# Who makes the exponents, how absolute turns are taken, and in which order ScalarE makes its sines: one change to the preparation of a three-layer tower

## What was changed

The product of abslog with the 37 multipliers moves from VectorE to GpSimd, where it is the first thing behind the wait for the inputs. The absolute turns are made by a bitwise and on the number's bits, with one operand, instead of a maximum of the number and its negative. The two sines of the x2 columns are issued behind the cosines of ar, p1 and p2 and no longer ahead of them, and VectorE waits for six of the table's parts, not eight.

```diff
@@ scalar @@
             sine("ai", both, AC, 1.0)
             sine("p1", im, PC, -1.0)
             sine("p2", re, PC, -1.0)
-            sine("x2", re, XC, -1.0)
-            sine("x2", im, XC, 1.0)
             act.wait_ge(S["turns_ready"], 2)
             cosine("ar", both, AC, 1.0)
             cosine("p1", re, PC, 1.0)
             cosine("p2", im, PC, -1.0)
+            sine("x2", re, XC, -1.0)
+            sine("x2", im, XC, 1.0)
             cosine("x1", both, XC, 1.0)
@@ vector @@
             full = [P, T, JM]
-            V.tensor_tensor(powers, abslog.unsqueeze(2).broadcast_to(full), mults_s.unsqueeze(1).broadcast_to(full),
-                            ALU.mult).then_inc(S["logs_ready"], 1)
             st.link(V.tensor_scalar(ph_k, phase, 1.0 / TWO_PI, MAGIC, ALU.mult, ALU.add))
@@ vector @@
             dve.wait_ge(S["turns_ready"], 1)
-            V.scalar_tensor_tensor(turns_abs, turns, -1.0, turns, ALU.mult, ALU.max).then_inc(S["turns_ready"], 1)
+            V.tensor_scalar(turns_abs.bitcast(I32), turns.bitcast(I32), 0x7FFFFFFF, None, ALU.bitwise_and).then_inc(S["turns_ready"], 1)
@@ vector @@
             dve.wait_ge(S["powers_ready"], 1)
-            dve.wait_ge(S["table_sin"], 8)
+            dve.wait_ge(S["table_sin"], 6)
             times_powers(COLS["ar"][0], 1, AC)
@@ gpsimd @@
+            pool.wait_ge(S["ab_loaded"], 48)
+            full = [P, T, JM]
+            Gp.tensor_tensor(powers, abslog.unsqueeze(2).broadcast_to(full), mults_s.unsqueeze(1).broadcast_to(full),
+                             ALU.mult).then_inc(S["logs_ready"], 1)
             pool.wait_ge(S["gp_ready"], 1)
             pool.wait_ge(S["table_ready"], 7)
```

## The computation

```python
def _L0_tok_ref(A_abslog, A_phase, C, L):      # (64, 64), (64, 64), x: (32, 64, 64, 2), L = 1024
    A = jnp.exp(A_abslog + 1j * A_phase)
    dtA = jnp.log(A)
    Cc = C[..., 0] + 1j * C[..., 1]
    Cc = Cc * (A - 1.0) / dtA
    t = jnp.arange(L, dtype=jnp.float32)
    K = jnp.exp(dtA[:, :, None] * t)
    K = jnp.einsum('chn,hnl->chl', Cc, K)
    return 2.0 * K.real
...
    h = _L0_tok_ref(L0_tok_A_abslog, L0_tok_A_phase, x, 1024)
    h = h + _L0_attn_ref(_layernorm(h, axis=-1), ...)
    h = h + _L0_ffn_ref(_layernorm(h, axis=-1), ...)
```

## Baseline

| what | us |
|---|---|
| time before, median of 3 runs (1140.56 to 1141.27) | 1141.06 |
| the profiled execution's own time | 1142.98 |
| its span | 1141.2 |
| the inputs of the preparation have landed | 3.96 |
| first line of the chain for the turns starts (line 933) | 6.60 |
| turns are there (end of line 940), sines start | 14.29 |
| a sine over 64 x 1024 (line 673), mean of 4 | 1.10 |
| the first y product starts (line 991), four take 2.50 together | 26.88 |
| one mixer chunk between 48 and 65 us / between 69 and 97 us | 5.7 / 4.0 |
| the last mixer sum ends (line 1018) | 100.24 |

### One profiled run, no edit

How to read it: one execution, slowest core, us unless ns; L and a number is a source line. 1 busy time by engine, 2 the same in 40 slices (tenths; PEclk the granted TensorE clock), 3 DMA queues, 4 the chain that set the end, 5 groups by cost and what they waited for, 6 DMA issues and landing times.

```text
span 1141.2 us, 21212 instructions
## 1 busy us (share of the span) xinstructions
PE 1047.2 (92%) x7392; PEld 560.1 (49%) x7392; DVE 841.5 (74%) x1608; ACT 513.2 (45%) x833; POOL 589.0 (52%) x517
## 2 busy tenths in 40 slices
PE   0786859999999999999999999999999994999998
PEld 0574334555555555554555555554545543455453
DVE  8997668687776868677776968677786837776765
ACT  5344474454546354454536354454546443222221
POOL 0554345474757456473756456474646543545441
PEclk9999788999999999999999999999999995999999
DMA  3577360433243242424233241433233076232211
GB/s 99 189 243 278 122 133 20 87 81 90 34 112 52 60 74 77 88 45 116 34 77 56 88 74 50 83 77 84 39 105 62 33 203 258 93 131 91 106 43 74
DMA packets 145436, 110.13 MB, mean 97 GB/s; under 512 B 112496, under 2 KB 131056, under 8 KB 145392
## 3 DMA queue, kind: packets, MB, share of 16 engines
q1 hardware_dynamic: 145392, 109.56, 35.5%
HBM read 51.85 MB, written 31.59 MB: 73 GB/s over the span
## 4 chain that ended last, share of the span: by engine, by line
PE 42%; DVE 24%; POOL 15%; issue 12%; ACT 4%; DMA 1%; SPq 1%; POOLq 0%; DVEq 0%; ACTq 0%
PE bank L451 23%; PE bank L644 13%; POOL s_work L1417 8%; PE bank L442 4%; POOL s_work L1426 4%; DVE s_work L1013 3%; DVE s_work L1168 3%; DVE s_weights L997 2%; POOL s_work L1421 2%; DVE s_work L1138 2%; ACT s_work L781 1%; ACT s_work L799 1%; DVE s_work L1145 1%; DVE s_work L1018 1%; PE bank L531 1%
## 5 line engine op out<-in xcount | busy, mean ns | idle before, releaser
L451 PE MATMUL bank<-s_weights,s_work 128*128 128x512 f16 x3072 | 693.9, 381 | 6.0 <-DVE s_work L1026 5.6
L451 PEld LDWEIGHTS bank<-s_weights,s_work 128*128 128x128 f16 x3072 | 294.1, 98 | 340.9 <-DVE s_work L1026 6.4
L1417 POOL TENSOR_TENSOR s_work<-s_work 128x512 f32<-128x512 f32 x240 | 310.0, 1292 | 100.2 <-ACT s_work L799 88.3
L799 ACT ACTIVATE s_work<-s_work 128x512 f32<-128x512 uint16 x256 | 178.5, 716 | 131.1 <-POOL s_work L1417 74.9
L644 PE MATMUL bank<-s_weights 128*128 128x512 f16 x672 | 147.5, 379 | 0.0
L774 ACT ACTIVATE s_work<-s_work 128x512 f32<-128x512 f32 x64 | 40.4, 631 | 163.7 <-POOL s_work L1421 163.7
L1057 DVE SCALAR_TENSOR_TENSOR s_work<-bank,s_work 64x512 f16<-64x512 f32 x64 | 44.1, 689 | 84.8 <-ACT s_work L745 84.3
L644 PEld LDWEIGHTS bank<-s_weights 128*128 128x128 f16 x672 | 65.7, 98 | 76.1
L1421 POOL TENSOR_TENSOR s_work<-s_work 128x512 f32<-128x512 f32 x64 | 66.7, 1042 | 67.8 <-DVE s_work L1141 67.8
L1168 DVE TENSOR_SCALAR s_work<-s_work 128x512 uint16<-128x512 uint16 x256 | 93.4, 424 | 0.0
L1404 POOL TENSOR_TENSOR s_work<-s_work,s_eps 128x1 f32<-128x1 f32 x16 | 6.0, 373 | 163.1 <-DVE s_work L1036 163.1
(11 more groups left out here) (115 smaller groups left out, 1191.4 us busy)
## 6 DMA issues: line engine op xcount, KB each, us to landing
s_work<-h_scratch SPq DMA_DIRECT2D x48, 512.0 KB, 4.1
s_work<-s_work SPq DMA_DIRECT2D x384, 64.0 KB, 2.2
s_work<-in_w_t SPq DMA_DIRECT2D x32, 512.0 KB, 4.8
h_scratch<-s_work SPq DMA_DIRECT2D x32, 512.0 KB, 2.8
out_h<-s_work SPq DMA_DIRECT2D x16, 512.0 KB, 2.6
wf_scratch<-s_work SPq DMA_DIRECT2D x7, 896.0 KB, 6.1
s_weights<-wf_scratch SPq DMA_DIRECT2D x7, 896.0 KB, 9.2
s_work<-in_c_t SPq DMA_DIRECT2D x16, 128.0 KB, 2.7
```

Source lines behind the costliest of these rows:

```text
L451: last = nc.tensor.matmul(bank[:, :], x[:, xp, k], w(k, wp, half), start=(k == 0 and n == 0), stop=(k == KT - 1 and n == 2))
L799: nc.scalar.activation(dq_term[:, v % 2] if v else dq_w, dq_mask[:, v % 4], ACT.Copy, scale=dq_lut[:, v:v + 1]).then_inc(S["dq_termed"], 1)
L1417: Gp.tensor_tensor(dq_w, dq_w, dq_term[:, v % 2], ALU.add).then_inc(S["dq_sum"], 1)
```

## Measured

The edit hardly moved the run time (-0.42%).

The kernel after takes 1136.43 us (median, 1135.72 to 1136.88), the kernel before 1141.33 us (1140.56 to 1142.26) beside it: ratio 0.9958, 95% interval 0.9948 to 0.9968, so 0.42% faster. All runs told here are fast ones, and their ratio as recorded can differ from the quotient of the two medians by up to 0.0008. That is more than the 4.9 us between the medians, because the profiled execution of before (1142.98 us) lies 1.65 us above the median of its kernel.

A forecast was written before the change was run, and what follows sets the result against it. It took the VectorE-ScalarE chain of the first 27 us and a VectorE-bound mixer as the bound; 2.2 us lost to GpSimd's product, mostly given back, left about 0.5 us more: 1141.5 us, range 1138.3 to 1143.9.

The forecast's parts named there:

- GpSimd's product, put at 4.8 us: Preparation: VectorE's chain probably waits for GpSimd's product, so the turns come near 16.5 us, not 14.29: 2.2 us lost.
- the other two parts of the change would give this back: Preparation: with reordered sines and one-operand absolute turns, VectorE resumes near 19.4 us, not 19.23.
- The forecast sum for the preparation: Preparation: the y products start near 27.4 us, not 26.88; about 0.5 us more, within 0.2%.
- the mixer is bound by VectorE: Mixer behind the first 27 us: VectorE bounds it, so what the preparation's chain gains or loses reaches the end whole.
- the way to a slower time: Mixer: the shift holds four more chunks at 5.7 us instead of 4.0, about 1148 us; slower had chance 0.17.
- the mixer's state could change only by a shift of the preparation: Mixer: the shift might hold four more chunks in the state where GpSimd's and VectorE's instructions collide, about 1148 us.

## Looking back

### Why the prediction was wrong

The main cause of the measured 0.42%: the change took one instruction off VectorE's stream ahead of the mixer. Thereby VectorE no longer stood idle for 0.22 us ahead of its sum for the mixer's chunk 3, its weight split came 0.18 us ahead of GpSimd's next request and not 0.14 us behind it, and four chunks that had taken 4.9 to 5.7 us because the two engines blocked each other took 4.0. The mixer shrank by 5.2 us; the preparation by 0.16 us, beside inputs that landed 0.43 us earlier. It is shown by the kernel before with nothing but one small constant set by GpSimd instead of VectorE, so with one VectorE instruction fewer (and one semaphore more): 0.9957 of the time of before (0.9941 to 0.9973), the same as the change (0.9958). And by the kernel after with one tiny instruction more on VectorE: 1.0000 of the time of before (0.9987 to 1.0013). So the gain is a by-product of the change and not what its three parts were made for.

Point by point:

- That GpSimd's product, put at 4.8 us, would hold up VectorE's chain: right in kind. GpSimd took 4.24 us, VectorE's first instruction of 64 elements took 4.25 us beside it, and the turns came 1.53 us later, counted from the landing of the inputs, where 2.2 us were forecast. The Trainium skill, page "SBUF — State Buffer", section "Who interferes with whom", states that VectorE in a mode that uses two ports, which a `tensor_scalar` can enter, contends with GpSimd, and that whichever issues first holds the shared port pair for the whole instruction while the other fully blocks. The trace agrees in the blocking, with GpSimd first at 3.59 us, VectorE's `tensor_scalar` behind it at 3.63 us, and 4.25 us for that one; in which mode it ran no run here shows.
- That the other two parts of the change would give this back: right. The order of the sines and the absolute turns alone moved the y products forward by 1.66 us; the absolute turns took 1.40 us, as forecast. The forecast sum for the preparation, 0.5 us more, against 0.16 us less measured, was off mostly by GpSimd's product: 4.24 us and not 4.8, since the duration for 512 elements was scaled up in proportion, and 2368 elements cost 1.79 ns each where 512 cost 2.04.
- That the mixer is bound by VectorE and so what the preparation's chain gains or loses reaches the end whole, and nothing else does: this is the step that failed. VectorE does set the mixer's pace, but the step took the mixer behind the preparation as a fixed length. The row of the chunks at 5.7 us was read, and even named as the way to a slower time if more of them fell into it; that the four already there could vanish was not considered, nor what had brought them in. The mixer got 5.2 us shorter, and the time fell by 4.9 us, by a way that the prediction used only with the opposite sign.
- That the mixer's state could change only by a shift of the preparation was also wrong. With GpSimd's product alone the y products came 1.5 us later, and the kernel was still 0.3% faster; with the other two parts alone they came 1.66 us earlier, the collisions stayed, and the kernel was 0.17% faster. The 0.22 us sit at one place of VectorE's stream, at 45.65, 45.19, 45.11 and 43.98 us in the four kernels that have them (the kernel before, the kernel before with one wait added in GpSimd's loop, the kernel after with one tiny VectorE instruction more, and the kernel with the other two parts alone), so they go by the place and not by the time.

Two other explanations fall. The moment at which TensorE comes up to its higher clock does not choose between the two courses: the first two matmuls that took 0.62 us or less, not 1.06, started 3.4 us after TensorE's first one with GpSimd's product alone (no collision), 4.1 us in the kernel before (collision), 5.2 us both with the other parts alone (collision) and with one VectorE instruction fewer (none), and 6.1 us in the kernel after (none). And the gain does not follow from the preparation's end: with a filler instruction of 0.18 us added on VectorE in the kernel after, just ahead of the sum of chunk 3 and long behind the preparation, all of it was gone (1140.97 us, 1.0002 of the time of before).

What stays open is why VectorE stands idle at that place. The trace names nothing that it waited for. Counted among all VectorE's records of the trace, waits included, the sum of chunk 3 has the same number in the four kernels that show it (and in the one with the filler, where it was also late); in the kernels with one instruction fewer the weight split has that number, and it follows on a sum that is still running, where a late start would be covered. That fits, but no run shows what happens there.

### What to carry to other kernels

Before a gain or a loss ahead of a loop is carried to the end, look whether the loop's turns are all equally long in the trace; if some take 5.7 us and others 4.0, find what brings the loop into the slow course and what brings it out, for a shift of 0.2 us can be worth more than the change itself. When a change moves an instruction from one engine to another, test it against a kernel that only adds or removes an idle instruction on that engine: here that alone was worth all of it. A loop in which VectorE's two-operand SBUF work and GpSimd's products are ordered by 0.15 us of luck should get a fixed order, and a single wait is not enough for that: added once, it moved the collision one chunk on (1.0003). Whether a wait in every chunk would pay was not tried.

### What the hardware showed that was not expected

- The order of two engines on their shared SBUF path can hold itself: one late start of 0.22 us was followed by three or four collided chunks in each of the three profiles that had it with nothing added to the mixer; the first of them is 0.9 us longer, the others 1.7. The profiled executions with four collided chunks took 1142.98 and 1143.15 us, those with none 1136.37 to 1136.87 us.
- A slower TensorE ended it: in the kernel before two matmuls took 1.06 us instead of 0.59 from 64.56 us on, GpSimd came late, and VectorE went first again. The same shows in all five profiles with collided chunks: the granted clock falls to 0.50 between 56.7 and 64.4 us, during the last of them, and the next chunks take 4.0 us. In the three without collisions it does not fall before 102 us, behind the mixer.
- The kernel that collides scatters more: 1138.37 to 1143.48 us in 41 runs of the kernel before beside the experiments, 1135.72 to 1136.88 us in 6 runs of the kernel after and 1135.94 to 1136.58 us in 5 with one VectorE instruction fewer. That the number of collided chunks differs from one execution to the next is a likely reason, by the two to four in the profiles; the timed executions have no trace to show it.
